# Layer-1 gelu in a fused four-layer block: one of two inner operations per expert moved from VectorE to GpSimd

**Trace summary.** How to read it: one execution, slowest core, us unless ns; L and a number is a source line. 1 busy time by engine, 2 the same in 40 slices (tenths; PEclk the granted TensorE clock), 3 DMA queues, 4 the chain that set the end, 5 groups by cost and what they waited for, 6 DMA issues and landing times.

```text
span 880.5 us, 18207 instructions
## 1 busy us (share of the span) xinstructions
PE 780.0 (89%) x6320; PEld 618.2 (70%) x6320; DVE 601.0 (68%) x2473; ACT 439.6 (50%) x898; POOL 78.7 (9%) x132
## 2 busy tenths in 40 slices
PE   3677999999999898898888888889798999999997
PEld 2343687888878676676777876667565678787987
DVE  4666656666667798895987967878786865554332
ACT  1242435344445697795886852423232344544543
POOL 4702102011000000000010100101010101000000
PEclk9966999999999999998999996999898999999999
DMA  6636000100001130000000000100000000000000
GB/s 161 192 85 187 26 1 13 38 1 1 2 2 48 49 97 1 2 1 2 1 2 1 1 2 25 49 1 2 0 2 1 1 2 1 8 1 2 7 7 8
DMA packets 22153, 22.74 MB, mean 26 GB/s; under 512 B 3104, under 2 KB 15920, under 8 KB 22064
## 3 DMA queue, kind: packets, MB, share of 16 engines
q1 hardware_dynamic: 22064, 21.57, 8.7%
HBM read 21.04 MB, written 0.52 MB: 24 GB/s over the span
## 4 chain that ended last, share of the span: by engine, by line
PE 61%; DVE 18%; ACT 10%; issue 6%; DMA 2%; SPq 2%; POOL 1%; ACTq 0%; DVEq 0%
PE ybank L476 17%; PE hbank L476 15%; PE sexp L476 10%; PE smax L476 10%; PE cbank L476 5%; DVE smax L1021 5%; ACT gelu_t L863 4%; ACT pre_act L863 3%; DVE hidden L1162 3%; DVE acc L1191 2%; DMA up_in<-in_up_w 1%; PE cbank L602 1%; DVE row_max L1021 1%; DVE qm_stack L1041 1%; ACT probs L816 1%
## 5 line engine op out<-in xcount | busy, mean ns | idle before, releaser
L816 ACT ACTIVATE probs<-sexp 128x1024 f32<-128x1024 f32 x96 | 99.0, 1031 | 115.0 <-PE sexp L476 109.3
L476 PE MATMUL ybank<-down_a,hidden 128*128 128x128 f32 x1024 | 129.4, 279 | 1.6 <-DVE acc L1191 1.6
L476 PEld LDWEIGHTS ybank<-down_a,hidden 128*128 128x128 f32 x1024 | 119.2, 192 | 8.1 <-issue 2.3
L476 PE MATMUL hbank<-normed_hi,up_hi 128*128 128x256 f32 x384 | 116.0, 302 | 5.0 <-ACT gelu_t L863 4.2
L1021 DVE CUSTOM_DVE_ANT_0 smax<-smax,mask 128x256 f32<-128x256 f32 x224 | 88.0, 455 | 38.8 <-PE smax L476 31.0
L476 PE MATMUL hbank<-normed_lo,up_hi 128*128 128x256 f32 x384 | 107.2, 279 | 0.0
L476 PE MATMUL hbank<-normed_hi,up_lo 128*128 128x256 f32 x384 | 107.1, 279 | 0.0
L1191 DVE SCALAR_TENSOR_TENSOR acc<-ybank,gate_use,acc 128x128 f32<-128x128 f32 x224 | 67.8, 344 | 43.9 <-PE ybank L476 43.5
L476 PEld LDWEIGHTS hbank<-normed_hi,up_hi 128*128 128x128 f32 x384 | 72.3, 188 | 12.3 <-issue 8.8
L476 PEld LDWEIGHTS sexp<-qm_stack,k_stack 32*128 32x128 f32 x512 | 40.8, 197 | 48.7 <-issue 44.9
L476 PE MATMUL ybank<-down_b,hidden 128*128 128x128 f32 x512 | 66.5, 284 | 7.6 <-issue 7.2
(11 more groups left out here) (177 smaller groups left out, 1446.6 us busy)
## 6 DMA issues: line engine op xcount, KB each, us to landing
up_in<-in_up_w SPq DMA_DIRECT2D x24, 256.0 KB, 2.6
pre_act<-in_mask SPq DMA_DIRECT2D x16, 256.0 KB, 2.9
glu_w<-in_glu_w SPq DMA_DIRECT2D x3, 512.0 KB, 5.2
x<-in_x SPq DMA_DIRECT2D x4, 128.0 KB, 2.3
ctx_t<-in_ctx_t SPq DMA_DIRECT2D x4, 128.0 KB, 2.5
out<-x SPq DMA_DIRECT2D x4, 128.0 KB, 1.8
wk<-in_wk SPq DMA_DIRECT2D x1, 256.0 KB, 3.0
wv<-in_wv SPq DMA_DIRECT2D x1, 256.0 KB, 3.4
```

Source lines behind the costliest of these rows:

```text
L476: return nc.tensor.matmul(o, lhs, rhs, **kw)
L816: last = act.activation(probs[:, k % PROBS, :, :, :].rearrange("p j t n -> p (j t n)"), sexp[:, :, :].rearrange("p j n -> p (j n)"), ACT.Exp)
```

**Timings so far.**

| what | value |
|---|---|
| median of 3 runs | 879.49 us |
| the profiled execution's own time | 882.35 us |
| its span | 880.5 us |
| PE / DVE / ACT / POOL busy in the span | 780.0 / 601.0 / 439.6 / 78.7 us |
| stretch 380 to 400 us: PE / DVE / ACT / POOL busy | 17.00 / 19.38 / 18.52 / 1.86 of 20 us |
| stretch 440 to 460 us: PE / DVE / ACT / POOL busy | 16.40 / 19.03 / 17.19 / 2.70 of 20 us |
| granted TensorE clock there | 0.99 and 1.00 |
| POOL, smallest tensor operation on 128x2 f32 (L407) | 224 ns, 222 ns |

**Computes.**

```python
def gelu_new(x):
    return 0.5 * x * (1.0 + jnp.tanh(_GELU_C * (x + 0.044715 * x * x * x)))
...
h = gelu_new(jnp.einsum('nc,ech->neh', xf, w_fc) + b_fc)
out = jnp.einsum('neh,ehc->nec', h, w_proj) + b_proj
y = jnp.einsum('nec,ne->nc', out, combine)
```

**Change tried.** The inner term of each expert's second half (u = 1) goes to GpSimd. It is one VectorE instruction before and two GpSimd instructions after, the second of which waits for the first. The first half (u = 0) stays on VectorE. Tanh of each half waits for a semaphore of its own. GpSimd has these in its program ahead of step 0 for expert 0 and at the start of step s for expert s.

```diff
+                def gelu_inner(n, e):
+                    k = EXPERTS * (n - LANES) + e
+                    pool.wait_ge(pre_ready, 2 * k + 2)
+                    pool.tensor_scalar(gelu_t[:, 1, :, :], gelu_t[:, 1, :, :], 1.0 / GELU_A, None, ALU.add)\
+                        .then_inc(square_ready, 1)
+                    pool.wait_ge(square_ready, k + 1)
+                    pool.tensor_tensor(gelu_t[:, 1, :, :], gelu_t[:, 1, :, :], pre_act[:, 1, :, :], ALU.mult)\
+                        .then_inc(inner_second, 1)
...
+                    gelu = f is not None and f // LANES == 1
+                    if gelu:
+                        gelu_inner(f, 0)
                     for s in range(SLOT_STEPS):
+                        if gelu and 1 <= s < EXPERTS:
+                            gelu_inner(f, s)
...
                 def gelu_tanh(n, e):
                     for u in range(2):
-                        act.wait_ge(inner_ready, 2 * (EXPERTS * (n - LANES) + e) + u + 1)
+                        act.wait_ge((inner_first, inner_second)[u], EXPERTS * (n - LANES) + e + 1)
                         act.activation(gelu_t[:, u, :, :], gelu_t[:, u, :, :], ACT.Tanh, scale=GELU_C * GELU_A)\
                            .then_inc(tanh_ready, 1)
...
                 def gelu_inner(n, e):
-                    for u in range(2):
-                        dve.wait_ge(pre_ready, 2 * (EXPERTS * (n - LANES) + e) + u + 1)
-                        dve.scalar_tensor_tensor(out=gelu_t[:, u, :, :], in0=gelu_t[:, u, :, :], scalar=1.0 / GELU_A,
-                                                 in1=pre_act[:, u, :, :], op0=ALU.add, op1=ALU.mult)\
-                           .then_inc(inner_ready, 1)
+                    k = EXPERTS * (n - LANES) + e
+                    dve.wait_ge(pre_ready, 2 * k + 1)
+                    dve.scalar_tensor_tensor(out=gelu_t[:, 0, :, :], in0=gelu_t[:, 0, :, :], scalar=1.0 / GELU_A,
+                                             in1=pre_act[:, 0, :, :], op0=ALU.add, op1=ALU.mult)\
+                       .then_inc(inner_first, 1)
```

More of the change, by code:

```diff
@@ L240, in flamingo_layers @@
         up_psum, hid_ready, y_psum, y_acc = sem("up_psum"), sem("hid_ready"), sem("y_psum"), sem("y_acc")
-        pre_ready, inner_ready, tanh_ready = sem("pre_ready"), sem("inner_ready"), sem("tanh_ready")
+        pre_ready, tanh_ready = sem("pre_ready"), sem("tanh_ready")
+        inner_first, square_ready, inner_second = sem("inner_first"), sem("square_ready"), sem("inner_second")
         glu_tanh = sem("glu_tanh")
```

**Outcome.** Run time went up by 5.6%.

The changed kernel took 927.84 us (median of 4 runs, 919.27 to 930.67) against 877.45 us before (4 runs). The ratio is 1.0565, 95% interval 1.0524 to 1.0606: slower by some 50 us. The profiled execution took 925.7 us, with a span of 924.0 us against 880.5. Some executions of a kernel are slower with a lower granted clock, so every ratio here leaves out those more than 1.5% above the fastest of their kernel.

A forecast was written before the change was run, and what follows sets the result against it. The prediction took a ring through ScalarE's squares, GpSimd's two operations and the second tanh to bound layer 1's experts: 6.7 against 5.58 us, +1.1 us over 32 experts, +35 us, giving 914 us, range 895 to 936.

The forecast's parts named there:

- the mechanism: Layer 1's experts: ScalarE, in program order, stands still behind the second tanh, which starts at 384.2 instead of about 382.6 us.
- The durations: GpSimd's two new operations on 128x512: add about 1.55 us, product about 1.25 us, 2.9 us with waits between them.
- The ring: Layer 1, per expert: squares 3.04 + 0.1 + GpSimd 2.9 + tanh 0.65 = 6.7 us, against 5.58 before.
- The sum: Layer 1's experts: +1.1 us each over 32 experts, +35 us in all.
- What VectorE's relief is worth: Layer 1: 0.684 us per expert, 22 us in all, leaves VectorE; it lies beside the ring and gives nothing back.
- The rival outcome: Layer 1: VectorE is the limit, GpSimd's operations hide, all 22 us return, 858 us; faster by over 2% had chance 0.04.

**Why the prediction was right.**

**The cause.** The kernel became slower because the GpSimd chain stands in a closed ring with ScalarE. ScalarE runs strictly in its program order; its second tanh waits for GpSimd's add (1.57 us) and product (1.34 us), which can start only when ScalarE's last square is done, and the next expert's first activation stands behind that tanh. The step from one expert to the next rose from 5.54 to 6.84 us, and the 28 steps make 36.3 of the 43.5 us by which the profiled execution became longer. From this chain of 2.92 us upwards the step followed its length nearly one for one: with the product replaced by a slower operation of one input (chain 3.14 us) it was 7.00 us, and with a third operation (chain 4.37 us) 8.32 us, 982.6 us in all. With the add left out of GpSimd's part (chain 1.40 us) it was 5.49 us, as before the change: so short a chain is nearly hidden, and other waits set the step.

**Which way and how much.** The forecast was 914 us, range 895 to 936, slower by 2% with a chance of 0.87. Measured were 927.84 us, +50 us against a forecast of +35 us. The direction and the mechanism held; the size was a third too low. Of the 15 us that were missing, the profiled executions show 8: 7.1 us in the seams between slots (below) and 1.1 us in the steps. The other 7 us are how far those two executions lie from the medians.

**The durations.** Scaled from smaller shapes, the add was put at 1.55 us and the product at 1.25 us. Their medians were 1.49 and 1.29, their means 1.57 and 1.34 us, so both terms were sized well. The means are above the shortest ones (1.487 and 1.260), since some of GpSimd's operations began while one of VectorE's was running and waited, up to 1.9 and 1.8 us.
The Trainium skill, GPSIMD Engine Reference, Elementwise — side-by-side cycle accounting, gives about 2.6 cycles of 1.2 GHz for an element of a two-input operation; that would be 1.11 us for 512 columns, an estimate by that page, plus a fixed part, and the trace's 1.26 us at the shortest agrees.
The Trainium skill, GPSIMD Engine Reference, Engine selection, puts one-input operations at roughly line rate; here the measurement decides otherwise: the one-input add took 1.49 us at the shortest, longer than the two-input product.

**The ring.** The forecast added up a ring of 6.7 us from the four pairs of activations, GpSimd's chain and one tanh; measured were 6.60 us in the undisturbed steps and 6.84 us in the mean. Of the 1.30 us per step, 1.06 are the bare ring (6.60 less the former mean of 5.54), and 0.24 are steps in which contention or other work comes on top. The sum took 32 experts at 1.1 us, 35 us. There are 28 steps within slots, at 1.30 us, 36 us. That the two come so close is partly luck, as too many steps at too little each; the last expert of each slot, which the sum counted like the others, lies in a seam.

**The term that was missing.** The seams, from the last expert of a slot to the first of the next, had no term of their own in the sum, beyond 1.1 us for that last expert. They added 7.1 us in three. In one seam of the kernel before, TensorE was busy for 0.17 us out of 2, and its clock was then granted at 0.50 for the 6 us that followed, in which it had work nearly all the time. In the profiled executions this befell one seam of three before and all three after the change; two seams with the same 128 matmuls took 17.98 us at a clock of 1.00 and 20.97 us at 0.84. No run separates the clock from the last expert's longer wait, but the timeline of the first seam does: of the 3.2 us that it became longer, 1.7 were there before the clock fell, and 1.5 arose from then on. Within the steps the clock fell too but did not set the pace: the second step of a slot took 7.00 us at a clock of 1.00 and at 0.76. Executions differ in the same way: those of the changed kernel had spans from 917.5 us at a mean clock of 0.948 to 929.0 us at 0.934.
The Trainium skill, TensorE: Matmul & The Clock Gate, What's actually happening, says that a gate in front of the array sets its clock by how busy the engine has been, at one of two levels, 1.2 and 2.4 GHz; the granted 0.50 and 1.00 agree.

**What VectorE's relief is worth.** The forecast said that it gives nothing back. In the changed kernel that was so: VectorE's idle time grew, 40.7 us of it waiting for tanh. But it is not worthless: with the second half's inner term left out on both engines the kernel took 869.6 us, 9.5 us less than before, of which up to 4 us may be a higher clock in parts that the change does not touch. This is the whole prize; the change ended 58 us above it.

**The rival outcome.** The forecast's way to the other side was that VectorE is the true limit and the new work hides behind the exponentials and the first tanh, for 858 us. It failed on both conditions. GpSimd needed 2.9 us where 1.3 were to be had (the exponentials and the first tanh, 381.24 to 382.6 us in the kernel before), and even free of charge the relief did not bring 22 us: VectorE, though busy for 19 of 20 us there, was not the limit.

**Contention.** That GpSimd and VectorE hold each other up when both work is real but not the main cause. With GpSimd doing the same two operations on tiles of its own beside the unchanged kernel, for which nothing waits, the time was 907.3 us, +29 us. These 29 us cannot be taken as a part of the change's 50: there VectorE's operations are links of the ring and are held up by GpSimd, while in the changed kernel the ring has passed to GpSimd. When the product was replaced by an operation of one input, VectorE's `hidden` went from 813 back to 698 ns, and the kernel took 941.1 us, 13 us more than the changed one, not less. What contention adds to the new ring is the lengthening of GpSimd's own two operations, means over shortest 0.17 us per expert, some 5 us in all (an estimate).
The Trainium skill, GPSIMD Engine Reference, Specifications, says that GpSimd shares its SBUF interfaces with VectorE, with contention for VectorE's instructions with two SBUF inputs or in a two-port mode. The traces agree for GpSimd's product: beside it, VectorE's inner term lasted up to 1.77 us and `hidden` up to 1.53 us in place of 0.68. Beside the one-input add they agree only in part: the add waited for a VectorE operation that was running, but none of the 24 VectorE operations that began 0.47 us or more into an add was held up (0.68 to 0.69 us).

**Placement.** With the two GpSimd operations on the first half, whose square is ready 1.4 us earlier, the kernel took 923.8 us, hardly better, where 885 to 903 were expected from the ring. The step fell only to 6.51 us, since VectorE's `hidden` becomes the last link of the ring and the product, which now starts beside VectorE's inner term, took 1.54 us in the mean.

**What to carry to other kernels.**

An engine that is 95% busy need not be the limit. Before moving work off it, find the ring that sets the step and ask at which point of it the moved work can start and who stands behind it in program order; a slower engine is free only up to the work that the waiting engine has in the meantime (here 1.3 us). Leaving the work out altogether, in an experiment, tells first what the relief can be worth: here at most 9.5 of 22 us.

**What the runs showed of the hardware.**

- GpSimd's one-input operation on 128x512 f32 took 1.49 us at the shortest, its two-input product 1.26 us.
- A VectorE operation with both inputs in SBUF (the inner term, `hidden`) and GpSimd's product do not run together: whichever came second waited. A pair that takes 1.28 us back to back lasted 2.38 us, and the product 1.67 us in place of 1.26.
- GpSimd's one-input operation of 1.49 us holds such a VectorE operation up only at its beginning. With two operations of one input on GpSimd, a VectorE operation of 0.68 us took 1.10 us when it began 0.07 us after GpSimd's, 0.89 at 0.26 us, 0.72 at 0.43 us, and 0.68 to 0.69 from 0.47 us on. The other way round, an add of the changed kernel that began 0.14 us after a VectorE operation took 1.9 us.
- The VectorE `tensor_scalar` of 128x128 that applies the attention's norm went from 339 to 858 ns in the mean of the 8 in the stretch of layer 1, beside the GpSimd work for which nothing waits.
- The GpSimd load that nobody waits for cost 29 us of 878.
- TensorE's clock fell to 0.50 after 2 us with 0.17 us of work, and the 6 us of nearly full work behind ran at it; after an idle stretch of the same length at the same point of another seam it stayed at 1.00. Executions of the changed kernel had mean clocks from 0.934 to 0.948 and spans from 929.0 to 917.5 us.
